# A graph kernel's dense adjacency build: windows of 17 nodes in five edge sets, with two unread products ahead of each unit

**Trace summary.** The page is one execution under the profiler, slowest core; times in us unless marked ns, Lnnn a source line. Parts: engine busy times, 40 slices in busy tenths (PEclk is TensorE's granted clock), DMA queues, the critical chain, the costliest instruction groups (busy, mean ns, idle before and its releaser), DMA issues.

```text
span 1193.7 us, 38149 instructions
## 1 busy us (share of the span) xinstructions
PE 1102.7 (92%) x15631; PEld 1003.2 (84%) x15631; DVE 858.4 (72%) x2323; ACT 630.6 (53%) x1180; POOL 59.7 (5%) x106
## 2 busy tenths in 40 slices
PE   7778877679999999999999899999999999999996
PEld 4666766669999999999984799679989989998885
DVE  4999889984444443444471643689999999999997
ACT  2777677760000000000011411489999999999996
POOL 1000000001111111111000011100000000000000
PEclk9998679999999999999999899999999999999999
DMA  5555445520000000000000000000000000000010
GB/s 78 73 76 76 63 66 74 71 56 3 3 3 3 2 3 2 2 3 3 2 2 1 2 3 2 2 25 13 24 13 24 13 23 13 24 13 24 13 29 13
DMA packets 135931, 28.04 MB, mean 23 GB/s; under 512 B 132609, under 2 KB 133093, under 8 KB 135778
## 3 DMA queue, kind: packets, MB, share of 16 engines
q1 hardware_dynamic: 132816, 25.25, 12.6%
q10 hardware_dynamic: 2962, 0.58, 0.3%
HBM read 24.97 MB, written 0.85 MB: 22 GB/s over the span
## 4 chain that ended last, share of the span: by engine, by line
PE 66%; DVE 10%; ACT 1%; issue 1%; ACTq 0%; DVEq 0%
PE bank L2081 33%; PE bank L2211 15%; PE bank L2207 7%; DVE Mr L1635 3%; PE bank L2024 3%; PE bank L2277 3%; PE bank L2016 2%; PE bank L1816 1%; DVE Mr L1645 1%; PE bank L2167 1%; ACT Mr L974 1%; PE bank L2103 1%; DVE spare L1591 0%; DVE F L1519 0%; PE bank L2008 0%
## 5 line engine op out<-in xcount | busy, mean ns | idle before, releaser
L2081 PE MATMUL bank<-GH,C 128*128 128x128 f16 x7100 | 397.7, 219 | 0.0
L2081 PEld LDWEIGHTS bank<-GH,C 128*128 128x128 f16 x7100 | 396.9, 98 | 0.1
L2211 PE MATMUL bank<-F,Mr 128*128 128x260 f16 (+1 forms) x2538 | 315.2, 258 | 6.8 <-DVE Mr L1645 3.6
L2211 PEld LDWEIGHTS bank<-F,Mr 128*128 128x128 f16 x2538 | 211.0, 97 | 27.5 <-DVE Mr L1645 4.4
L1635 DVE TENSOR_TENSOR Mr<-Mr,C 128x640 f16<-128x640 f16 x461 | 212.5, 489 | 21.6 <-ACT Mr L974 19.5
L818 ACT ACTIVATE plo<-bank 128x256 f32<-128x256 f32 (+1 forms) x84 | 30.2, 361 | 357.5 <-PE bank L2081 346.0
L1266 DVE TENSOR_TENSOR S<-bank,plo 128x256 f32<-128x256 f32 (+1 forms) x84 | 33.2, 395 | 213.3 <-ACT plo L818 213.2
L2207 PE MATMUL bank<-FN,C 128*128 128x130 f16 x1850 | 177.5, 220 | 0.3
L974 ACT ACTIVATE Mr<-cold,eaT 128x640 f16<-128x640 f32 x231 | 172.0, 820 | 9.2 <-PE bank L2211 7.1
L974 ACT ACTIVATE Mr<-eaT 128x640 f16<-128x640 f32 x230 | 171.2, 819 | 7.2 <-PE bank L2211 6.0
L1864 PE MATMUL bank<-ohk,ohp 128*128 128x150 f16 x968 | 118.5, 250 | 59.4 <-DVE ohp L1076 42.7
(11 more groups left out here) (277 smaller groups left out, 1043.6 us busy)
## 6 DMA issues: line engine op xcount, KB each, us to landing
raw<-in_edges_dram SPq DMA_DIRECT2D x237, 68.0 KB, 2.4
cold<-minus_dram SPq DMA_DIRECT2D x10, 320.0 KB, 3.4
eaT<-minus_dram SPq DMA_DIRECT2D x9, 320.0 KB, 3.3
xs<-in_x_dram SPq DMA_DIRECT2D x1, 800.0 KB, 4.3
out_dram<-xs SPq DMA_DIRECT2D x4, 160.0 KB
raw<-in_edges_dram ACTq DMA_DIRECT2D x5, 68.0 KB, 3.3
dsts<-in_dst_dram SPq DMA_DIRECT2D x1, 240.0 KB
dsts<-in_dst_dram ACTq DMA_DIRECT2D x1, 180.0 KB
```

Of the source, the lines that this page charges most:

```text
L2081: last = pe.matmul(bank[:, b, jj * 2 * D:(jj + 1) * 2 * D], C[:, t, (t0 + jj) * P:(t0 + jj + 1) * P], GH[:, par, t, :], start=t == 0 and j ...
L2211: return pe.matmul(bank[:, k, a_:z_], Mr[:, mi % RB, j * P:(j + 1) * P], F[:, t, a_:z_], start=start, stop=t == T - 1)
```

**Starting point.**

| | us |
|---|---|
| median of 3 runs (lowest, highest) | 1187.07 (1185.75, 1187.61) |
| the profiled execution's own time | 1195.53 |
| its span | 1193.7 |
| busy: PE, PEld | 1102.7, 1003.2 |
| busy: DVE, ACT, POOL | 858.4, 630.6, 59.7 |
| mean granted TensorE clock | 0.972 |

**Task.**

```python
# 3125 nodes with 64 features, 100000 edges sorted by dst, 32 attributes an edge
x = _layernorm(x + _L0_gnn_ref(x, src, dst), axis=-1)      # 10 hops
x = _layernorm(x + _L1_gnn_ref(x, edge_index, edge_attr_32, ...), axis=-1)
x = _layernorm(x + _L2_gnn_ref(x, ..., src, dst), axis=-1) # 2 hops
x = _layernorm(x + _L3_gnn_ref(x, edge_index, ...), axis=-1)
# each hop:
msg = h[src]
agg = jax.ops.segment_sum(msg, dst, num_segments=n)
# layer 1 also sums the edges' attributes:
msg = x[src] + (edge_attr @ We + be)
agg = jax.ops.segment_sum(msg, dst, num_segments=x.shape[0])
```

**Modification.** Windows have 17 nodes and K = 5 sets of 128 edges instead of 13 and 4; a group has 8 windows in two units of 4 instead of 11 in units of 3, 4 and 4, and there are 23 groups, the last of them behind the loop. PART lists the products of a window (set, first node, last node), NODES the nodes that each set's ohk covers, 31 node places a window instead of 26. Ahead of each unit's wait TensorE multiplies iota_p with 512 columns of iota_key twice into bank 7, which nobody reads. VectorE's wait for the pl values moves from the front of the group to the first ohp comparison, and the work between the units is ordered anew. Semaphore counts, loads and the padding behind the edges are adapted. The build's code for one group behind the loop is added on each engine.

```diff
--- before.py
+++ after.py
@@ -41,10 +41,10 @@
     E = dst.shape[0]
     DE = edges.shape[1] - 2
     T = -(-N // P)
-    W = 13
-    K = 4
-    WG = 11
-    G = 22
+    W = 17
+    K = 5
+    WG = 8
+    G = 23
     SLOT = P * K
     NW = W * WG * G
     ROW = 160
@@ -78,11 +78,11 @@
     SEED = float(0x5F3759DF)
     RING = 3
     SLOTS = 2
-    PART = ((0, 0, 6), (2, 6, 13), (1, 2, 11), (3, 9, 13))
-    NODES = ((0, 6), (2, 11), (6, 13), (9, 13))
+    PART = ((0, 0, 6), (2, 6, 14), (4, 14, 17), (1, 3, 10), (3, 10, 17))
+    NODES = ((0, 6), (3, 10), (6, 14), (10, 17), (14, 17))
     WIDE = [(T * (b_ - a_) + 1) // 2 * 2 for a_, b_ in NODES]
     OK = [sum(WIDE[:k]) for k in range(K + 1)]
-    UNITS = ((0, 3), (3, 7), (7, WG))
+    UNITS = ((0, 4), (4, WG))
     U = 4
     LAG = 3
     NU = len(UNITS)
@@ -305,7 +305,7 @@
 
 
         AGO = WG
-        HALVES = ((0, 6), (6, WG))
+        HALVES = ((0, 4), (4, WG))
 
         def back(w):
 
@@ -534,6 +534,9 @@
 
                         sp.wait_ge(s_lo, i * 4 + (par * 2 + half + 1))
                         load_half(g, par, half)
+            for half in range(2):
+                sp.wait_ge(s_lo, 2 * (G - 3) + half + 1)
+                load_half(G - 1, 0, half)
 
             for o_, i_ in ((w2[0:D, :], W2),
                            (w2[D:S1, :], b2[None, :]), (wlr[:, 0:D], Wl), (wlr[:, D:2 * D], Wr), (wg[0:D], Wg.rearrange("k (h d) -> k h d", h=H)),
@@ -543,7 +546,7 @@
                 sp.dma_start(o_, i_).then_inc(s_w, 16)
             for j_, i_ in enumerate((b1, gamma, beta)):
                 sp.dma_start(vecs[:, j_:j_ + 1], i_[:, None]).then_inc(s_w, 16)
-            sp.wait_ge(s_lo, (G - 1) * 2)
+            sp.wait_ge(s_lo, G * 2)
             sp.wait_ge(s_ohj, G)
             sp.wait_ge(s_pl, G)
             sp.dma_start(xs[:], x).then_inc(s_x, 16)
@@ -636,7 +639,7 @@
             pool.memset(C[:, :, NW:TP], 0.0).then_inc(s_iota, 1)
             pool.memset(eaT[0:S1, NW:TP], 0.0).then_inc(s_iota, 1)
             pool.memset(eahl[:, :, 2 * DE:2 * DE + 1], 1.0).then_inc(s_iota, 1)
-            pool.wait_ge(s_iota, 10)
+            pool.wait_ge(s_iota, 11)
             pool.wait_ge(s_x, 16)
 
             def side(kk, b):
@@ -732,7 +735,7 @@
                 act.dma_start(raw[:, 0, w0 + w], edges[bass.ds(s, SLOT), :].rearrange("(k p) c -> p k c", p=P)).then_inc(s_raw[0], 16)
             for o_, i_ in ((weS[0:DE, :], We), (weS[DE:2 * DE, :], We), (weS[2 * DE:S1, :], be[None, :]), (w1[0:D, :], W1), (w1[D:P, :], W1)):
                 act.dma_start(o_, i_).then_inc(s_w1, 16)
-            act.wait_ge(s_iota, 10)
+            act.wait_ge(s_iota, 11)
 
             def positions(i, k):
 
@@ -763,23 +766,23 @@
 
             def build_group(i, par, more, before_it=True):
                 for w in range(WG):
-                    if w == 6 and before_it:
+                    if w == 4 and before_it:
                         act.wait_ge(s_mea, i * 2 + par)
                     evict(i, par, w)
-                    if w == 3:
+                    if w == 2:
                         low_attrs(i, par, 1)
-                    if more and w == 9:
+                    if more and w == 6:
                         low_attrs(i, par + 1, 0)
-                    if more and w in (5, 10):
-                        high_attrs(i, par + 1, w // 10)
-                    if more and w == 4:
+                    if more and w in (3, 7):
+                        high_attrs(i, par + 1, w // 7)
+                    if more and w == 5:
                         positions(i, par + 1)
-                    if w == 6 and before_it:
+                    if w == 4 and before_it:
                         edge_part(i * 2 + (par - 1))
                     if w == 4 and not before_it:
                         act.wait_ge(s_wet, 1)
                         act.activation(weT[:], bank[0:D, 6, 0:S1], ACT.Copy).then_inc(s_weT, 1)
-                    if w == 8 and not before_it:
+                    if w == 7 and not before_it:
                         act.wait_ge(s_ew, 1)
                         act.activation(weS[:], bank[0:S1, 6, P:P + D], ACT.Copy).then_inc(s_weS, 1)
                 act.activation(eaT[0:S1, bass.ds((i * 2 + par) * (WG * W), WG * W)], pea[par][0:65, 0:WG * W], ACT.Copy).then_inc(s_eaev, 1)
@@ -799,7 +802,8 @@
                 for par in range(2):
                     build_group(i, par, True)
             build_group(G // 2 - 1, 0, True)
-            build_group(G // 2 - 1, 1, False)
+            build_group(G // 2 - 1, 1, True)
+            build_group(G // 2, 0, False)
 
             def low(kk, b, extra=0):
 
@@ -1026,7 +1030,7 @@
                 v.sem_inc(s_cnt, 1)
                 v.wait_ge(s_start, b + 1)
                 v.tensor_scalar(starts_row[:, b * P:(b + 1) * P], bank[0:1, b, 0:P], -float(ROW), 0.0, ALU.add, ALU.max).then_inc(s_startrow, 1)
-            v.wait_ge(s_iota, 7)
+            v.wait_ge(s_iota, 8)
 
             def pairs(ap, n):
                 return ap.rearrange("p (n e) -> p n e", e=2)[:, None, :, :].to_broadcast([P, n, ap.shape[1] // 2, 2])
@@ -1066,27 +1070,27 @@
             def build_unit(i, par, u):
                 w0, w1_ = UNITS[u]
                 n = w1_ - w0
-                o = (par + u) % SLOTS * U
+                o = (par * NU + u) % SLOTS * U
 
                 v.wait_ge(s_ohused, i * (2 * WG) + (par * WG + AGO + (UNITS[u - SLOTS][1] if u >= SLOTS else UNITS[u + NU - SLOTS][1] - WG)))
                 for k in range(K):
                     half = WIDE[k] // 2
                     v.tensor_tensor(ohk[:, o:o + n, OK[k]:OK[k + 1]].rearrange("p w (n e) -> p w n e", e=2), pairs(iota_key[:, OK[k]:OK[k + 1]], n),
                                     key2[:, par, w0:w1_, k, None, :].to_broadcast([P, n, half, 2]), ALU.is_equal)
+                if u == 0:
+                    v.wait_ge(s_pl, i * 2 + (par + 1))
                 v.tensor_tensor(ohp[:, o:o + n].rearrange("p w k (n e) -> p (w k) n e", e=2), pairs(iota_p[:], n * K),
                                 pl2[:, par, w0:w1_].rearrange("p w k e -> p (w k) e")[:, :, None, :].to_broadcast([P, n * K, P // 2, 2]), ALU.is_equal).then_inc(s_oh, 1)
 
             def build_group(i, par, more):
-                v.wait_ge(s_pl, i * 2 + (par + 1))
                 c.here()
-                for u in range(NU):
-                    build_unit(i, par, u)
-                    if u == 1:
-                        rest(i, par, 1)
-                    elif more and u == 2:
-                        rest(i, par + 1, 0)
-                    if more and u:
-                        keys(i, par + 1, u - 1)
+                build_unit(i, par, 0)
+                rest(i, par, 1)
+                build_unit(i, par, 1)
+                if more:
+                    keys(i, par + 1, 0)
+                    rest(i, par + 1, 0)
+                    keys(i, par + 1, 1)
 
             for step in range(2):
                 keys(0, 0, step)
@@ -1839,7 +1844,7 @@
                 last.then_inc(s_rows, 1)
             begin(1)
 
-            pe.wait_ge(s_iota, 10)
+            pe.wait_ge(s_iota, 11)
             pe.wait_ge(s_cst, 3)
             idle_products(7, 46, iota_p[:], iota_key[:, 0:512])
 
@@ -1855,8 +1860,9 @@
                 wi = g * WG + w
                 r = w % RING
                 u = [u_ for u_ in range(NU) if UNITS[u_][0] <= w][-1]
-                o = (par + u) % SLOTS * U + w - UNITS[u][0]
+                o = (par * NU + u) % SLOTS * U + w - UNITS[u][0]
                 if w == UNITS[u][0]:
+                    idle_products(7, 2, iota_p[:], iota_key[:, 0:512])
                     pe.wait_ge(s_oh, g * NU + (u + 1))
                 pe.wait_ge(s_evict, wi + (1 + AGO - back(w)))
                 for q_, (k, j0, j1) in enumerate(PART):
@@ -1888,7 +1894,7 @@
                     if not par and w == 3:
                         pe.wait_ge(s_wes, 2)
                         pe.matmul(bank[0:D, 6, 0:S1], weS[:], ident[0:S1, 0:S1], start=True, stop=True).then_inc(s_wet, 1)
-                    if not par and w == 7:
+                    if not par and w == 6:
                         pe.wait_ge(s_weT, 1)
                         pe.matmul(bank[0:S1, 6, P:P + D], weT[:], w1[0:D, :], start=True, stop=True).then_inc(s_ew, 1)
                     window(0, par, w, par == 0)
@@ -1899,6 +1905,11 @@
                         if w == 2:
                             edge_part(i * 2 + (par - 1))
                         window(i, par, w, False)
+            pe.wait_ge(s_ohj, G)
+            for w in range(WG):
+                if w == 2:
+                    edge_part(G - 2)
+                window(G // 2, 0, w, False)
             for wi in range(G * WG - LAG, G * WG):
                 pe.wait_ge(s_evict, wi + 1 + AGO)
                 last = sums_of(wi, wi == G * WG - 1)
@@ -2340,7 +2351,7 @@
 
     packed["edges"] = _np.concatenate([_np.asarray(inputs["src"])[:, None], _np.asarray(inputs["dst"])[:, None],
```

(2 more changed lines are left out.)

**Forecast.** VectorE was taken to bound the build of C. Its build time falling from 224 to 213 us gave 11 us, regained low clock 6 us, together 17 us, for 1170 us, range 1161 to 1181.

**Effect.** Change in run time: +1.8%.

| | us |
|---|---|
| before, median (lowest, highest) | 1186.46 (1181.99, 1196.95) |
| after, median (lowest, highest) | 1210.13 (1207.44, 1211.07) |
| ratio after / before, with its 95% interval | 1.0181 (1.0148 to 1.0215) |
| forecast | 1170, range 1161 to 1181 |

The kernel became 24 us slower, and 40 us slower than forecast. From the last ohp comparison to the end of the span it is 1193.7 - 256.4 = 937.3 us before and 1208.2 - 269.2 = 939.0 us after, so nearly all of the difference lies in the build. The profile of the kernel before is of an execution of 1195.5 us, 9 us above that kernel's median, with a mean granted clock of 0.972, where most of its executions showed 0.984 to 0.992; the profile after is of a typical one, 1210.0 us. So the two profiles are 14.5 us apart where the medians are 24, and the kernel before is drawn with more time at the low clock than it has as a rule.

What follows compares the result with a forecast made beforehand.

Steps and rivals of the forecast that it cites:

- VectorE bounds the build: Build of C: VectorE, busy 30.00 of 30 us at full clock, sets the pace; 10.2 us a group becomes 9.2 to 9.3.
- the fit from the old rows: VectorE's instructions in the build: durations of about 0.16 us fixed plus 0.525 ns a column.
- The step that failed: VectorE, build: summed durations less overlap taken as group time, 22 x 10.2 = 224 against 23 x 9.25 = 213, 11 us less.
- The step on the clock: TensorE, build: busy share rises from 0.71 towards 0.83, so the granted clock was expected to hold.
- The gain from a clock that holds: Build's low-clock stretch: costs 1.3 us a group, about 8 us in all, mostly regained; 6 us counted.
- Behind the build nothing changes: After the build of C: everything was expected to stay as it was.
- The unread products: TensorE, build: 2,048 idle columns a group, part of 11,900 against 11,000 columns, in a shorter group with higher busy share.
- The other way the forecast named: Build: low clock over half of it, 12.2 us a group there, build 247 us, 12 more: 1199 us; slower given 0.07.

**Why the prediction was wrong.**

**The main cause.** In the changed build VectorE, which sets the pace, waits once a group for ScalarE's float16 copy of the next group's attributes, and that copy stands behind TensorE's fourth window. And while TensorE waits for VectorE's one-hots, it has a long gap in which, or right behind which, its granted clock falls to the lower level; that stretches the four windows, and the wait with them. With the gap filled by 12 more unread products (products into a bank that nobody reads) the clock was 1.00 instead of 0.81 between 30 and 250 us, and the time 1190.5 instead of 1210.1 us: 19.6 us for the clock. There, at the full clock, a group took 10.15 us, of which VectorE was idle 0.85, and 19.2 us in all between 30 and 250 us: taken off, as an estimate, they leave 1171.3, about the 1170 us of the forecast. The two are not independent. With VectorE's subtraction for the first half of a group's attributes made later, where it does not wait for the copy, and nothing else changed, the time fell by 20.8 us, to 1189.4; with both the move and a held clock it fell by 28.5 us, to 1181.7, and not by 40. Whether it is the larger windows, the two units or the new order of the work that brings the wait was not tried one by one; the moved subtraction shows that the order alone can take most of it away.

**VectorE bounds the build, and its work shrinks from about 10.2 to 9.25 us a group: right, and not enough.** Its own work measured 10.3 us a group in the old build and 9.3 in the new one, each with the clock held, and the comparisons of 2,560 columns took 1,480 ns where the fit from the old rows gave 1,500. The subtraction of 640 float32 columns took 821 ns on average. The Trainium skill, VectorE: DVE Perf Modes, section on the TRN2 errata, has (N + 151) / 0.96 ns for a float32 tensor_tensor, from which 824 ns is the estimate for 640: the trace agrees, though the same subtraction took 838 ns in the kernel before.

**The step that failed: VectorE's busy time was taken for the group's time.** The forecast added durations on the busiest engine and left out what each of them waits for. Where VectorE was below full in the old build, it was put down to TensorE at the low clock and expected to go; the wait for ScalarE's copy, which stood in that profile, was not priced. In the old build the handover from ScalarE cost VectorE 8.3 us between 30 and 250 us, and VectorE had more one-hots to make between; in the new one it cost 35.9 us, and 48.1 without the unread products. The chain is short enough to add up from the rows: at the full clock TensorE's four windows take 3.3 us, then ScalarE's eviction and copy some 1.2 us more (0.5 and 0.75), while VectorE has only one unit's one-hots and a few short instructions to make in that time. At the lower level the four windows took 5.4 us, and the wait grew from 0.61 to 2.59 us.

**The step on the clock failed too.** It was argued that a higher busy share keeps the clock up. Between 30 and 250 us TensorE's busy share did rise, from 165.85 to 178.44 of 220 us (in part because products take longer at the low clock), and its mean clock fell from 0.90 to 0.81. As there are two levels, 2 x (1 - 0.81) x 220 = 84 us passed at 1.2 GHz, against 44 us in the profile of the kernel before, which is of an execution with more of it than most. The work is more, but it lies worse. In the old build the gaps ahead of a unit were 0.35 to 1.46 us between 70 and 100 us, where the clock was full. In the new one, between 30 and 250 us, 20 gaps stand ahead of groups' first units: with or right behind each of the 12 of 1.95 to 2.68 us the clock fell, and behind none of the 8 of 1.05 to 1.80. That no single length decides is in the other traces: with the subtraction moved the clock fell behind some gaps of 1.86 us and not behind others, and in the old build it fell at about 100 us behind gaps no longer than before. That the unread products in these gaps hold the clock is shown by adding them and by leaving them out. Adding them shortens the gaps and makes the engine busier at once, so which of the two does it is not shown. The Trainium skill, TensorE: Matmul & The Clock Gate, section "A second HAM failure mode: psum-queue depth-cycling", tells of a kernel whose clock swings between its two levels since TensorE idles for short times between groups of products; this trace agrees, with 12 low stretches between 30 and 250 us.

**The gain from a clock that holds was counted too high.** The forecast read 8 us of low clock out of the profiled execution, 1195.5 us, hoped for 6 of them, and took them off the median of 1187.1, whose executions had less to give. Two unread products ahead of each unit of the old build held its clock at 1.00 and took 4 us off its median.

**Behind the build nothing changes: right.** From the last ohp comparison to the end it is 937.3 us before and 939.0 after.

**The unread products: right in sign, too weak in number.** That they lie in gaps and feed the clock was right. Leaving them out made the kernel slower still, 1227.9 us at a clock of 0.72, and two ahead of each unit of the old build made it 4 us faster, 1181.7 us at a clock of 1.00. But two shortened a gap of the old build by only about 0.45 us (from 1.44 to 0.99), and the changed build has gaps of 2.5 us.

**The other way the forecast named was near, with the wrong weight.** It had the low clock over half the build as the way to lose: a build of 247 us, 12 more than the old one's, hence 1199 us, with a chance of 0.07. Much of that state came, with 84 of 220 us at the low level. The build was longer than that by some 6 us: a group took 11.0 us on average, 253 us for 23, as the price was worked out from TensorE's columns alone and not from the wait that they stretch. And the 12 us were added to the median of 1187.1, while the old build's 235 us were read from the execution of 1195.5; added to that one they give 1207.5, near the 1210.1 measured.

**What the change is worth against the old kernel.** At the held clock the old steps took 1181.7 us (two unread products ahead of each unit) and the new ones 1190.5 (14 and 2): 8.8 us of the 24 lost are there at the full clock. A group of 8 windows then takes 10.15 us where one of 11 took 10.3, and there are 23 instead of 22: 10.15 x 23 - 10.3 x 22 is about 7 us. The other 15 us are the lower clock: holding it gave the new steps 19.6 us and the old ones 4. With the later subtraction as well as a held clock the new steps took 1181.7 us, level with the old: a wait of 0.47 us a group for the second half of the attributes remained, and the group took 9.88 us instead of the 9.25 forecast. So windows of 17 nodes, which save VectorE about 1.0 us of work a group and add a group, have shown no gain in time here; whether they would with an order free of waits is open.

**What to carry to other kernels.**

When the busiest engine's work shrinks, add up the ring through the other engines as well: by the ring is meant the chain of engines that each wait for the one before, from VectorE's one-hots over TensorE's products and ScalarE's copy back to VectorE. Here VectorE's work shrank by 1.0 us a group, and a wait of 0.85 us stood in its place even at the full clock. Price the ring at TensorE's lower clock too: its four windows took 5.4 us there instead of 3.3, and VectorE waited 2.59 us instead of 0.61. Add the savings to the same execution that they were read from. And look at where TensorE's gaps lie, not only at its busy share: unread products in one long gap a group gained 20 us here, even though they are more work.

**What the runs showed of the hardware that was not expected.**

- More work on TensorE made the kernel faster twice: 14 unread products of 512 columns ahead of a group's first unit held a clock of 1.00 and took 19.6 us off, and six a group in the old build took 4 us off. They cost little, though TensorE was then busy 214.44 of 220 us: VectorE's wait at the full clock was 0.85 us a group with 14 ahead of the first unit, and 0.61 in a group at the full clock with two.
- The clock and the wait feed each other. Moving only the subtraction that waited, with the two unread products as they were, raised the clock between 30 and 250 us from 0.81 to 0.89; holding only the clock cut VectorE's wait for the copy there from 35.9 to 19.2 us. Each alone gave 20 to 21 us, both together 28.5.
- The kernel before ran between 1182 and 1197 us, and its time went with the mean granted clock: 1182.44 us at 0.987, 1191.15 us at 0.973, 1197.21 us at 0.964. The unread products in the old build removed the low stretches, and its times lay between 1181.0 and 1182.2 us.
